# One graph layer on one core: VectorE makes all of y in the attention visits, and ScalarE writes the exponentials straight into PSUM

## The chip, the cores and the metric

The kernel runs on one core of a Trainium2 chip. The metric is the device time of one execution in microseconds (us). A core has five engines with a queue of instructions each: TensorE (PE in the rows; its weight loads are PEld), VectorE (DVE), ScalarE (ACT), GpSimd (POOL) and SyncE (SP). They order their work by semaphores, here called counters, since each counts events up. SBUF is the working memory of 128 partitions; PSUM is the memory that TensorE writes to, in banks of 512 float32 values for each partition.

## The reference, cut to what matters

The layer normalises 6250 nodes of 256 channels, and adds to each node the results of three parts: a graph attention over 200,000 edges, a linear attention ("mix"), and eight experts. Only the graph attention matters here:

```
e      = leaky_relu(a_src[src] + a_dst[dst], 0.2)          # one value an edge and head, 4 heads
e_exp  = exp(e - e_max[dst])                               # e_max: largest e of each destination
alpha  = e_exp / segment_sum(e_exp, dst)[dst]
out    = segment_sum(alpha[:, :, None] * xp[src], dst)     # xp = x @ W, 4 heads of 64
```

The edges are sorted by destination. The kernel sums `e_exp * xp[src]` and `e_exp` together (64 channels and a one for each head, so 4 x 65 = 260 columns) and divides at the end.

## The kernel before, in words

`prepare` projects the nodes and writes a table of 264 columns a node to memory. `attend` is the part that is changed, and `experts` follows it.

In `attend` the edges are in groups of 512, four chunks of 128. GpSimd gathers each chunk's 128 rows of the table into a ring `xg` of 16 groups, with one indirect DMA a chunk (L746, 1564 of them). Groups are read in *visits*: one visit adds one group's edges to one block of 128 destinations. There are 439 visits, in 55 *steps* of eight (the last has seven).

A step goes like this. ScalarE copies the source scores out of the ring. TensorE, VectorE and ScalarE find the running maximum of each destination, and TensorE looks up for each edge the maximum and the destination's score (L1036, counter `looked_up`). VectorE makes the scores `sc` in four instructions (L1268 to L1274), ScalarE takes their exponentials into `w` (L897), and VectorE copies `w` into a PSUM bank as `w_v` (L1278). ScalarE has by then also made `fo`, by which old sums are scaled down (L893), and VectorE copies it into the same bank as `fo_v` (L1276). That bank, `ps_v`, holds also the numbers 0 to 127 that VectorE compares with to build the one-hot matrices `hot` (L1149).

Then come the eight visits. For visit v:

- VectorE multiplies three of the four chunks of the group by their weights: `y` (L1285, 128x780). ScalarE makes the fourth chunk in four instructions, one a head (L905, 128x65 each). Both wait until TensorE has done visit v-2, since `y` has two buffers.
- ScalarE widens the one-hot matrix to float32 (`hotw`, L964).
- TensorE multiplies the two (L1053): eight matrix multiplications a visit. It waits for `y_done` (VectorE's count) before the first chunk and for `y_done_act` (ScalarE's) before the fourth, and its last one counts up `y_summed`.
- VectorE scales the destination block's old sums (L1422) and adds TensorE's product (L1427), the add of visit v-1 after the y of visit v.

Between the y of visit 1 and the sum of visit 0 VectorE builds two parts of the next step's `hot`.

What sets the order around the change: every engine's code is written out step by step, so its order is fixed. GpSimd frees the ring by a table of numbers: before every eight gathers it reads a number and waits until both `y_done` and `y_done_act` have reached it (L737 and L738).

Beside the visits a step carries a part of the mix: steps 0 to 20 the keys of two blocks each (here *key steps*), later steps the queries of one block, or of two in the *double steps*. In a double step ScalarE works on the second block's queries (`fourth`, L946 to L949) between its y of visit 0 and its y of visit 1, and waits for TensorE there.

Of the kernel before, what the change touches and what calls it, by code (L numbers as in the profile page):

```python
# [29 lines left out]
P = 128  # L30
# [5 lines left out]
CH = 4  # L36
# [102 lines left out]
def prepare(nc, io, dr, K):  # L139
# [470 lines left out]
    running_max state_saved old_shifted old_done fold_z fold_leaky fold_arg fold_done hot_turned hot_t_done looked_up score_z score_leaky score_less  # L610
    score_capped weights_done values_copied q_turned q_squared q_fourth mix_products mix_copied hot_widened y_done_act max_joined tail_first tail_second
    tail_third pair_parts max_shifted max_leaky y_done y_summed acc_scaled acc_done asrc_packed iota_set weights_spread fold_spread groups_landed
    k_products k_biased k_squared k_less k_scales k_normed k_sums_done k_sums_added k_columns_added one_set k_rooted kv_products kv_done root_bounded
# [3 lines left out]
def attend(nc, io, dr, K):  # L617


    with ExitStack() as ctx:  # L620
# [25 lines left out]
        sc = m.sb("sc", [P, SV * CH * HEADS])  # L646
        w = m.sb("w", [P, SV * CH, HEADS])
        ps_t, ps_fml, ps_q, ps_v = (m.ps(n, [P, 512]) for n in ("ps_at", "ps_fml", "ps_q", "ps_v"))
# [26 lines left out]
         saved, old1, old_d, z_d, lk_d, fa_d, fo_d, ho_d, ht_d, look_d, s1_d, s2_d, s3_d, s4_d, w_d,  # L675
         vo_d, qt_d, q2_d, q4_d, mix_d, mixc_d, hotw_d, ya_d, msum_d, tp1_d, tp2_d, tp3_d, pp_d, z1_d, lk1_d,
         y_d, py_d, sc_d, acc_d, as_d, iota_d, wv_d, fov_d, landed,
         k_d, kb_d, k2_d, kr1_d, kr_d, kn_d, ka_d, kas_d, col_d, one_d, root_d, kv_d, kvs_d, lim_d, rec_d, kv1_d,
         fq1_d, fq2_d, froot_d, fq3_d, base_d, dg_d) = (K.att[n] for n in ATTEND_COUNTS)
        YV = CH - 1  # L680
        SN, S0, S1, S2 = 1, 1, 1 + HEADS * SV, 1 + 2 * HEADS * SV
# [45 lines left out]
        with nc.Block() as block:  # L727
            @block.gpsimd
            def _(pool):
                def octet(q, o, first):  # L730

                    pool.wait_ge(idx_in[o % IDX], 16 * (o // IDX) + 16)
                    settle(pool, settled)
                    for u in range(min(OCT, NG - o * OCT)):
                        if u % PACE == 0:
                            free = pool.value_load(K.freed[0:1, bass.ds(o * (OCT // PACE) + u // PACE, 1)],
                                                   min_val=ONE, max_val=ONE + NG + NX)  # L737
                            pool.wait_ge(y_d, free)  # L738
                            pool.wait_ge(ya_d, free)
                            settle(pool, settled)  # L740
                        for j in range(CH):
                            if j == CH - 1 and not (first and u == 0):
                                pool.wait_ge(got[(u - 1) % 2], o * (16 * CH * OCT // 2) + 16 * CH * ((u - 1) // 2 + 1))
                                pool.sem_inc(landed, 1)
                            c = u * CH + j
                            pool.indirect_dma_start(  # L746
                                xg[:, q * OCT + u, j, :], None, dr["table"],
                                bass.IndirectOffsetOnAxis(ap=idx[o % IDX][:, c:c + 1], axis=0)).then_inc(got[u % 2], 16)
# [9 lines left out]
            def _(sp):  # L758
# [32 lines left out]
                def body(q, i, n):  # L791
# [12 lines left out]
                    if n(1) == FREE:  # L804
                        sp.wait_ge(mix_out, 16 + 16 * IB)
                        sp.wait_ge(y_d, ONE + FREE * SV)
                        sp.wait_ge(ya_d, ONE + FREE * SV)
                        sp.dma_start(K.t7, dr["mix"][0:IN_, :].rearrange("(j p) c -> p j c", p=P)).then_inc(first_in, 16)
# [19 lines left out]
            def _(act):  # L828
# [28 lines left out]
                def body(q, i, n):  # L857
# [38 lines left out]
                    act.wait_ge(s4_d, ONE + n(1) + 1)  # L896
                    act.activation(w[:], sc[:].rearrange("p (c h) -> p c h", h=HEADS), ACT.Exp).then_inc(w_d, 1)  # L897
                    for v in range(visits_in(n(1))):
                        if v >= 2:
                            widen(v, q, n)  # L900
                        act.wait_ge(w_d, ONE + n(1) + 1)
                        act.wait_ge(py_d, ONE + seen(n(1)) + max(v - 1, 0))
                        for h in range(HEADS):
                            at = slice(h * HC, (h + 1) * HC)
                            mul = act.activation(y[v % 2][:, YV, at],  # L905
                                                 xg[:, bass.ds(slot[v], 1), YV, at].rearrange("p o c -> p (o c)"), ACT.Copy,
                                                 scale=w[:, v * CH + YV, h:h + 1])
                        mul.then_inc(ya_d, 1)
                        if 1 <= v <= 6 and n(1) < NS - 1:
# [67 lines left out]
            def _(pe):  # L977
# [12 lines left out]
                def body(q, i, n):  # L990
# [55 lines left out]
                    for v in range(visits_in(n(1))):  # L1046
# [3 lines left out]
                        for j in range(CH):  # L1050
                            if j == YV:
                                pe.wait_ge(ya_d, ONE + seen(n(1)) + (v + 1))
                            mm = pe.matmul(ps_y[v % 2][:, 0:RW], hotw[v % 2][:, j, :], y[v % 2][:, j, :],  # L1053
                                           start=(j == 0), stop=(j == CH - 1))
# [81 lines left out]
            def _(dve):  # L1136
# [38 lines left out]
                def body(q, i, n):  # L1175
# [86 lines left out]
                    if n(1) < NS - 1:  # L1262
                        build(2, *nxt)
                    dve.wait_ge(look_d, ONE + n(1) + 1)
                    lk = ps_l[:, 0:SV * CH * 2 * HEADS].rearrange("p (v j s) -> p v j s", j=CH, s=2 * HEADS)
# [6 lines left out]
                    dve.tensor_tensor(scv, scv, lk[:, :, :, 0:HEADS], ALU.subtract).then_inc(s3_d, 1)  # L1272
                    dve.wait_ge(s3_d, ONE + n(1) + 1)
                    dve.tensor_scalar(sc[:], sc[:], 0.0, None, ALU.min).then_inc(s4_d, 1)  # L1274
                    dve.wait_ge(fo_d, ONE + n(1) + 1)
                    dve.tensor_copy(fo_v, fo[:]).then_inc(fov_d, 1)  # L1276
                    dve.wait_ge(w_d, ONE + n(1) + 1)
                    dve.tensor_copy(w_v, w[:]).then_inc(wv_d, 1)  # L1278
                    dve.wait_ge(wv_d, ONE + n(1) + 1)
                    dve.wait_ge(fov_d, ONE + n(1) + 1)  # L1280
                    last_visit = visits_in(n(1))
                    for v in range(last_visit + 1):
                        if v < last_visit:
                            dve.wait_ge(py_d, ONE + seen(n(1)) + max(v - 1, 0))
                            dve.tensor_tensor(y[v % 2][:, 0:YV].rearrange("p j (h c) -> p j h c", c=HC),  # L1285
                                              xg[:, bass.ds(slot[v], 1), 0:YV, 0:RW].rearrange("p o j (h c) -> p (o j) h c", c=HC),
                                              bc(w_v[:, v * CH:v * CH + YV, :], 3, HC), ALU.mult).then_inc(y_d, 1)
                        if v == 1 and n(1) < NS - 1:
# [626 lines left out]
```

## Time and profile before

| what | us |
|---|---|
| median of three runs | 4534.25 (4511.57 to 4534.61) |
| the profiled execution | 4508.38, of it the span of the page 4506.5 |
| TensorE busy, its weight loads | 3043.2, 2287.2 |
| VectorE busy | 2269.3 |
| ScalarE busy | 1530.3 |
| GpSimd busy | 1490.1 |

The visits lie between 218 us and 3466 us of the span. In a page's group the number behind the count is the busy time, then the mean of one in ns, and behind the bar the time that the engine sat idle just before, with what ended most of it. "remote" there means a counter that rose long after the instruction that counts it up had ended by the record.

### The profile page before, as it was taken

To read this page: it belongs to the slowest core of one execution; us is meant where nothing else is said; L and a number is where in the kernel's file an instruction comes from. 1 tells how busy PE (TensorE), PEld (TensorE's weight loads), DVE (VectorE), ACT (ScalarE), POOL (GpSimd) and SP (SyncE) were. 2 spreads that over 40 slices of the span, in tenths; PEclk is the share of its full clock that TensorE was granted. 3 is DMA by queue.
4 is the path that set the end of the run, shared out by engine and by line. 5 is a ranking of instruction groups with operands and counts; after the bars stand their busy time and mean duration, and the time that the engine had idled before them with its cause. 6 is when DMAs were issued, how large, how long until landed. Compare 5 with 4: busy or idle time off the path is not lost. (4 is left out here: it accounts for less than half of the span.)

```text
span 4506.5 us, 61863 instructions
## 1 busy us (share of the span) xinstructions
PE 3043.2 (68%) x18584; PEld 2287.2 (51%) x18584; DVE 2269.3 (50%) x6615; ACT 1530.3 (34%) x4018; POOL 1490.1 (33%) x1580
## 2 busy tenths in 40 slices
PE   6345565565555566656665555655557999999999
PEld 5334454454444455545554444544445666666665
DVE  5244454454544444444444454544546666666653
ACT  2123333233333333333333333333334333333333
POOL 2455444445443454443444444344440000000000
PEclk8677766677766777676777777676768999999999
DMA  7232222323222233222333222222223110101100
GB/s 244 82 83 79 76 75 78 81 79 83 74 70 62 75 87 89 80 79 75 81 86 86 74 74 69 68 75 71 77 71 108 30 33 25 33 9 33 32 10 9
DMA packets 208686, 315.91 MB, mean 70 GB/s; under 512 B 84449, under 2 KB 142818, under 8 KB 208226
## 3 DMA queue, kind: packets, MB, share of 16 engines
q0 software_dynamic: 75360, 212.42, 17.8%
q1 hardware_dynamic: 125250, 92.39, 6.9%
q10 hardware_dynamic: 7744, 7.15, 0.5%
q8 instruction: 151, 2.47, 0.2%
q14 instruction: 181, 1.48, 0.1%
HBM read 279.46 MB, written 26.86 MB: 68 GB/s over the span
## 5 line engine op out<-in xcount | busy, mean ns | idle before, releaser
L746 POOL DMA_INDIRECT xg<-edge_table,idx x1564 | 1484.8, 949 | 1825.8 <-ACT y L905 805.2
L1053 PE MATMUL ps_y<-y,hotw 128*128 128x260 f32 x3512 | 1036.1, 460 | 819.8 <-DVE y L1285 634.0
L1053 PEld LDWEIGHTS ps_y<-y,hotw 128*128 128x128 f32 x3512 | 793.1, 233 | 1039.2 <-ACT hotw L964 651.1
L1427 DVE TENSOR_TENSOR acc<-acc,ps_y 128x260 f32 x439 | 186.7, 425 | 1252.6 <-remote 999.2
L964 ACT CAST hotw<-hot 128x512 f32<-128x512 bf16 x439 | 265.8, 620 | 1023.6 <-remote 737.7
L905 ACT ACTIVATE y<-xg,w 128x65 f32 x1756 | 464.3, 337 | 11.3 <-issue 4.2
L855 ACT COPY hot_t<-ps_o 128x1024 bf16<-128x1024 bf16 x220 | 212.9, 1014 | 659.1 <-remote 510.2
L1285 DVE TENSOR_TENSOR y<-xg,ps_v 128x780 f32<-128x780 f32 x439 | 417.1, 961 | 8.8 <-DVE ps_v L1278 0.5
L1803 DVE SCALAR_TENSOR_TENSOR xg<-ps_ye,wts,xg 128x256 f32<-128x256 f32 x392 | 189.7, 484 | 400.5 <-PE ps_ye L1593 400.3
L1593 PE MATMUL ps_ye<-wo,xg 128*128 128x256 f32 x1568 | 352.8, 382 | 0.7 <-DVE xg L1803 0.7
L1583 PE MATMUL ps_h<-xg,w 128*128 128x448 f32 x896 | 348.2, 542 | 1.0 <-issue 0.5
L1583 PE MATMUL ps_h<-tables,w 128*128 128x448 f32 x896 | 345.9, 539 | 0.0
L1636 ACT ACTIVATE tables<-ps_h,bnb,bns 128x448 f32<-128x448 f32 x224 | 162.1, 724 | 494.3 <-PE ps_h L1583 494.3
L1593 PEld LDWEIGHTS ps_ye<-wo,xg 128*128 128x128 f32 x1568 | 280.0, 189 | 81.7 <-DVE xg L1803 13.3
L1149 DVE TENSOR_TENSOR hot<-ps_v,tables 128x1024 bf16<-128x1024 f32 x220 | 263.2, 1217 | 0.0
L1583 PEld LDWEIGHTS ps_h<-tables,w 128*128 128x128 f32 x896 | 170.2, 190 | 166.5 <-issue 124.9
L1583 PEld LDWEIGHTS ps_h<-xg,w 128*128 128x128 f32 x896 | 170.9, 191 | 150.9 <-issue 126.9
L1636 ACT ACTIVATE xg<-ps_h,bnb,bns 128x448 f32<-128x448 f32 x224 | 162.0, 723 | 174.7 <-PE ps_h L1583 174.7
L1422 DVE TENSOR_TENSOR acc<-acc,ps_v 128x260 f32 x439 | 182.8, 416 | 0.1
L1036 PE MATMUL ps_fml<-pair,hot_t 128*128 128x8 bf16 x5280 | 147.4, 175 | 44.5 <-ACT hot_t L855 44.0
L1036 PEld LDWEIGHTS ps_fml<-pair,hot_t 128*128 128x128 bf16 x5280 | 146.8, 101 | 49.2 <-ACT hot_t L855 49.0
L1789 DVE SCALAR_TENSOR_TENSOR xg<-bo,wts,xg 128x256 f32<-128x256 f32 x392 | 160.2, 480 | 3.6
(283 smaller groups left out, 3244.7 us busy)
## 6 DMA issues: line engine op xcount, KB each, us to landing
xg<-edge_table,idx POOLq DMA_INDIRECT x1564
mix_rows<-kk SPq DMA_DIRECT2D x49, 257.0 KB
xg<-mix_rows SPq DMA_DIRECT2D x7, 1799.0 KB, 7.7
xb<-in_xt SPq DMA_DIRECT2D x50, 128.0 KB
xnk<-in_x SPq DMA_DIRECT2D x50, 128.0 KB
x<-in_x SPq DMA_DIRECT2D x7, 896.0 KB, 13.2
xt<-in_xt SPq DMA_DIRECT2D x7, 896.0 KB, 13.1
xb<-in_xt SPq DMA_DIRECT2D x24, 256.0 KB
```

What stands on the lines that cost most here:

```text
L746: pool.indirect_dma_start(xg[:, q * OCT + u, j, :], None, dr["table"], bass.IndirectOffsetOnAxis(ap=idx[o % IDX][:, c:c + 1], axis=0)).the ...
L855: act.copy(hot_t[:, 2 * p:2 * p + 2, :].rearrange("p v n -> p (v n)"), ps_o[p % 2][:]).then_inc(ht_d, 1)
L905: mul = act.activation(y[v % 2][:, YV, at], xg[:, bass.ds(slot[v], 1), YV, at].rearrange("p o c -> p (o c)"), ACT.Copy, scale=w[:, v * CH ...
L964: act.copy(hotw[v % 2][:], hot[q][:, v, :, :]).then_inc(hotw_d, 1)
L1036: mm = pe.matmul(ps_l[:, c * 8:c * 8 + 8], hot_t[:, v, j * P:(j + 1) * P], pair[:, k, :, v], start=(k == 0), stop=(k == 2))
L1053: mm = pe.matmul(ps_y[v % 2][:, 0:RW], hotw[v % 2][:, j, :], y[v % 2][:, j, :], start=(j == 0), stop=(j == CH - 1))
L1149: dve.tensor_tensor(hot[q][:, part * k:(part + 1) * k, :, :].rearrange("p v j n -> p (v j) n"), bc(iota, 1, k * CH), bc(rel, 2, P), ALU.is ...
L1285: dve.tensor_tensor(y[v % 2][:, 0:YV].rearrange("p j (h c) -> p j h c", c=HC), xg[:, bass.ds(slot[v], 1), 0:YV, 0:RW].rearrange("p o j (h ...
L1583: mm = pe.matmul(ps_h[g % 4][:, 0:HN], wl[:, kh, e, mh * P:(mh + 1) * P], src[:, kh, half * HN:(half + 1) * HN], start=(kh == 0), stop=(kh ...
L1593: mm = pe.matmul(ps_y[j % 2][:, 0:D], h2[:, kh, j * P:(j + 1) * P], wo[:, kh, e, :], start=(kh == 0), stop=(kh == 1))
L1636: act.activation((h1, h2)[layer][:, mh, half * HN:(half + 1) * HN], ps_h[g % 4][:, 0:HN], ACT.Relu, bias=K.bnb[:, layer, c:c + 1], scale=K ...
L1803: dve.scalar_tensor_tensor(yb[q][:, j, :], ps_y[j % 2][:, 0:D], wts[q][:, j, e:e + 1], yb[q][:, j, :], ALU.mult, ALU.add).then_inc(S["expe ...
```

## The change

VectorE's y covers all four chunks (128x1040). ScalarE's fourth chunk goes, with its counter `y_done_act` and the three waits for it (TensorE's, GpSimd's, and one of SyncE's near the end). ScalarE writes the exponentials into `w_v` in PSUM itself, and `w` and VectorE's copy go. VectorE's copy of `fo` moves up, ahead of the scores, and with it its wait for `fo`: the last score instruction now waits for that copy, so that VectorE and ScalarE are not in that bank at once.

```diff
@@ act
-                    act.activation(w[:], sc[:].rearrange("p (c h) -> p c h", h=HEADS), ACT.Exp).then_inc(w_d, 1)
+                    act.activation(w_v, sc[:].rearrange("p (c h) -> p c h", h=HEADS), ACT.Exp).then_inc(w_d, 1)
                     for v in range(visits_in(n(1))):
                         if v >= 2:
                             widen(v, q, n)
-                        act.wait_ge(w_d, ONE + n(1) + 1)
-                        act.wait_ge(py_d, ONE + seen(n(1)) + max(v - 1, 0))
-                        for h in range(HEADS):
-                            at = slice(h * HC, (h + 1) * HC)
-                            mul = act.activation(y[v % 2][:, YV, at],
-                                                 xg[:, bass.ds(slot[v], 1), YV, at].rearrange("p o c -> p (o c)"), ACT.Copy,
-                                                 scale=w[:, v * CH + YV, h:h + 1])
-                        mul.then_inc(ya_d, 1)
@@ pool
                             pool.wait_ge(y_d, free)
-                            pool.wait_ge(ya_d, free)
@@ pe
                         for j in range(CH):
-                            if j == YV:
-                                pe.wait_ge(ya_d, ONE + seen(n(1)) + (v + 1))
@@ dve
+                    dve.wait_ge(fo_d, ONE + n(1) + 1)
+                    dve.tensor_copy(fo_v, fo[:]).then_inc(fov_d, 1)
                     dve.wait_ge(look_d, ONE + n(1) + 1)
...
                     dve.wait_ge(s3_d, ONE + n(1) + 1)
+                    dve.wait_ge(fov_d, ONE + n(1) + 1)
                     dve.tensor_scalar(sc[:], sc[:], 0.0, None, ALU.min).then_inc(s4_d, 1)
-                    dve.wait_ge(fo_d, ONE + n(1) + 1)
-                    dve.tensor_copy(fo_v, fo[:]).then_inc(fov_d, 1)
                     dve.wait_ge(w_d, ONE + n(1) + 1)
-                    dve.tensor_copy(w_v, w[:]).then_inc(wv_d, 1)
-                    dve.wait_ge(wv_d, ONE + n(1) + 1)
-                    dve.wait_ge(fov_d, ONE + n(1) + 1)
...
-                            dve.tensor_tensor(y[v % 2][:, 0:YV].rearrange("p j (h c) -> p j h c", c=HC),
-                                              xg[:, bass.ds(slot[v], 1), 0:YV, 0:RW].rearrange("p o j (h c) -> p (o j) h c", c=HC),
-                                              bc(w_v[:, v * CH:v * CH + YV, :], 3, HC), ALU.mult).then_inc(y_d, 1)
+                            dve.tensor_tensor(y[v % 2][:].rearrange("p j (h c) -> p j h c", c=HC),
+                                              xg[:, bass.ds(slot[v], 1), :, 0:RW].rearrange("p o j (h c) -> p (o j) h c", c=HC),
+                                              bc(w_v[:, v * CH:(v + 1) * CH, :], 3, HC), ALU.mult).then_inc(y_d, 1)
```

VectorE's queue in step 0, from the third part of the next `hot` to the first y, before (`ps_v` is the bank of `fo_v` and `w_v`; an ISA row is the register work for the ring's slot):

```order
L1149 TENSOR_TENSOR hot<-ps_v,tables 128x1024
L1268 TENSOR_TENSOR sc<-asrc,ps_fml 128x128
L1270 SCALAR_TENSOR_TENSOR sc<-sc 128x128
L1272 TENSOR_TENSOR sc<-sc,ps_fml 128x128
L1274 TENSOR_SCALAR sc<-sc 128x128
L1276 COPY ps_v<-fo 128x32
L1278 COPY ps_v<-w 128x128
L1285 ISA
L1285 TENSOR_TENSOR y<-xg,ps_v 128x780
```

The same place in VectorE's queue with the change (line numbers are the changed file's):

```order
L1135 TENSOR_TENSOR hot<-ps_v,tables 128x1024
L1251 COPY ps_v<-fo 128x32
L1256 TENSOR_TENSOR sc<-asrc,ps_fml 128x128
L1258 SCALAR_TENSOR_TENSOR sc<-sc 128x128
L1260 TENSOR_TENSOR sc<-sc,ps_fml 128x128
L1263 TENSOR_SCALAR sc<-sc 128x128
L1269 ISA
L1269 TENSOR_TENSOR y<-xg,ps_v 128x1040
```

The copy of `fo` has moved from behind the scores to ahead of them, the copy of `w` is gone, and y is a third longer.

ScalarE's queue in step 0, from `fo` to the widening of visit 2, before (the two y rows stand eight times in a row, four heads of visits 0 and 1):

```order
L893 ACTIVATE fo<-zz 128x32
L832 ACTIVATE dbig<-dlist 32x512
L897 ACTIVATE w<-sc 128x128
L905 ISA
L905 ACTIVATE y<-xg,w 128x65
...
L838 TENSOR_LOAD slot
L964 CAST hotw<-hot 128x512
```

The same place in ScalarE's queue with the change:

```order
L889 ACTIVATE fo<-zz 128x32
L828 ACTIVATE dbig<-dlist 32x512
L893 ACTIVATE ps_v<-sc 128x128
L834 TENSOR_LOAD slot
L952 CAST hotw<-hot 128x512
```

Every y of ScalarE is gone, so between the exponentials and the next step its visits hold the widening and register loads alone, beside what the mix asks for.

## Rows read from the trace of the kernel before

**Rows 1.** Page, costliest groups: the gathers and VectorE's add.

```profile
L746 POOL DMA_INDIRECT xg<-edge_table,idx x1564 | 1484.8, 949 | 1825.8 <-ACT y L905 805.2
...
L1427 DVE TENSOR_TENSOR acc<-acc,ps_y 128x260 f32 x439 | 186.7, 425 | 1252.6 <-remote 999.2
```

**Rows 2.** Waits of GpSimd, 250 to 3400 us: total, times, longest.

```profile
POOL xg L746 <- ACT y L905: 799.8, 68, 31.2
POOL xg L746 <- DVE y L1285: 480.4, 30, 28.5
```

**Rows 3.** Busy time by stretch: length, PE, PEld, DVE, ACT, POOL, PEclk, DMA, GB/s.

```profile
3416.00:3449.00 33.00, 28.09 (x260) 24.09 (x260) 25.40 (x77) 18.91 (x58) 0.00 (x0) 0.86 0.19 65
...
2006.00:2073.00 67.00, 40.98 (x291) 34.79 (x290) 28.29 (x80) 22.74 (x67) 30.24 (x32) 0.65 0.30 82
```

**Rows 4.** Timeline at 2030 us: start, length, instruction, count, idle before and releaser.

```profile
2030.65 0.43 DVE L1427 TENSOR_TENSOR acc<-acc,ps_y 128x260 f32 x1 [13.96 <-remote]
2030.99 0.96 DVE L1285 TENSOR_TENSOR y<-xg,ps_v 128x780 f32<-128x780 f32 x1
2031.16 1.07 ACT L905 ACTIVATE y<-xg,w 128x65 f32 x4
...
2033.00 0.95 POOL L746 DMA_INDIRECT xg<-edge_table,idx  x1 [5.49 <-ACT y L905]
```

**Rows 5.** Timeline at 2275 us, two visits ahead of a gather.

```profile
2275.75 0.96 DVE L1285 TENSOR_TENSOR y<-xg,ps_v 128x780 f32<-128x780 f32 x1
...
2277.42 0.96 DVE L1285 TENSOR_TENSOR y<-xg,ps_v 128x780 f32<-128x780 f32 x1
...
2279.25 0.94 POOL L746 DMA_INDIRECT xg<-edge_table,idx  x1 [7.01 <-ACT y L905]
```

**Rows 6.** Timeline at 2002 to 2006 us, from `fo` to the first y.

```profile
2002.35 0.25 ACT L893 ACTIVATE fo<-zz 128x32 f32<-128x32 f32 x1
...
2003.93 0.38 DVE L1268 TENSOR_TENSOR sc<-asrc,ps_fml 128x128 f32<-128x128 f32 x1
...
2005.26 0.31 ACT L897 ACTIVATE w<-sc 128x128 f32<-128x128 f32 x1 [2.17 <-DVE sc L1274]
2005.60 0.29 DVE L1278 COPY ps_v<-w 128x128 f32<-128x128 f32 x1 [0.27 <-ACT w L897]
...
2006.05 1.84 DVE L1285 TENSOR_TENSOR y<-xg,ps_v 128x780 f32<-128x780 f32 x2
```

**Rows 7.** One line's instructions: ScalarE's squares from PSUM into PSUM.

```profile
L929 ACT ACTIVATE ps_q<-ps_q x41: 368/368/377, 209.3 to 1453.0; 128x256 f32<-128x256 f32 x41
```

**Rows 8.** Timeline at 406 to 411 us, a key step.

```profile
406.56 0.25 ACT L893 ACTIVATE fo<-zz 128x32 f32<-128x32 f32 x1
406.61 0.37 DVE L1268 TENSOR_TENSOR sc<-asrc,ps_fml 128x128 f32<-128x128 f32 x1
...
408.71 1.84 DVE L1285 TENSOR_TENSOR y<-xg,ps_v 128x780 f32<-128x780 f32 x2
...
411.37 0.94 POOL L746 DMA_INDIRECT xg<-edge_table,idx  x1 [17.18 <-DVE y L1285]
```

**Rows 9.** Timeline at 2073 to 2079 us, the start of a double step.

```profile
2072.89 1.84 DVE L1285 TENSOR_TENSOR y<-xg,ps_v 128x780 f32<-128x780 f32 x2
...
2077.31 1.05 ACT L905 ACTIVATE y<-xg,w 128x65 f32 x4
...
2079.14 0.95 POOL L746 DMA_INDIRECT xg<-edge_table,idx  x1 [26.44 <-ACT y L905]
```

**Rows 10.** Timeline at 3422 us, visits after the last gather.

```profile
3422.24 0.42 DVE L1427 TENSOR_TENSOR acc<-acc,ps_y 128x260 f32 x1
3422.58 0.96 DVE L1285 TENSOR_TENSOR y<-xg,ps_v 128x780 f32<-128x780 f32 x1
3423.45 0.42 DVE L1422 TENSOR_TENSOR acc<-acc,ps_v 128x260 f32 x1
...
3423.99 0.43 DVE L1427 TENSOR_TENSOR acc<-acc,ps_y 128x260 f32 x1
```

More of the change, by code:

```diff
@@ L610 @@
     running_max state_saved old_shifted old_done fold_z fold_leaky fold_arg fold_done hot_turned hot_t_done looked_up score_z score_leaky score_less
-    score_capped weights_done values_copied q_turned q_squared q_fourth mix_products mix_copied hot_widened y_done_act max_joined tail_first tail_second
-    tail_third pair_parts max_shifted max_leaky y_done y_summed acc_scaled acc_done asrc_packed iota_set weights_spread fold_spread groups_landed
+    score_capped weights_done values_copied q_turned q_squared q_fourth mix_products mix_copied hot_widened max_joined tail_first tail_second
+    tail_third pair_parts max_shifted max_leaky y_done y_summed acc_scaled acc_done asrc_packed iota_set fold_spread groups_landed
     k_products k_biased k_squared k_less k_scales k_normed k_sums_done k_sums_added k_columns_added one_set k_rooted kv_products kv_done root_bounded
@@ L646, in attend @@
         sc = m.sb("sc", [P, SV * CH * HEADS])
-        w = m.sb("w", [P, SV * CH, HEADS])
         ps_t, ps_fml, ps_q, ps_v = (m.ps(n, [P, 512]) for n in ("ps_at", "ps_fml", "ps_q", "ps_v"))
@@ L675, in attend @@
          saved, old1, old_d, z_d, lk_d, fa_d, fo_d, ho_d, ht_d, look_d, s1_d, s2_d, s3_d, s4_d, w_d,
-         vo_d, qt_d, q2_d, q4_d, mix_d, mixc_d, hotw_d, ya_d, msum_d, tp1_d, tp2_d, tp3_d, pp_d, z1_d, lk1_d,
-         y_d, py_d, sc_d, acc_d, as_d, iota_d, wv_d, fov_d, landed,
+         vo_d, qt_d, q2_d, q4_d, mix_d, mixc_d, hotw_d, msum_d, tp1_d, tp2_d, tp3_d, pp_d, z1_d, lk1_d,
+         y_d, py_d, sc_d, acc_d, as_d, iota_d, fov_d, landed,
          k_d, kb_d, k2_d, kr1_d, kr_d, kn_d, ka_d, kas_d, col_d, one_d, root_d, kv_d, kvs_d, lim_d, rec_d, kv1_d,
          fq1_d, fq2_d, froot_d, fq3_d, base_d, dg_d) = (K.att[n] for n in ATTEND_COUNTS)
-        YV = CH - 1
         SN, S0, S1, S2 = 1, 1, 1 + HEADS * SV, 1 + 2 * HEADS * SV
@@ L806, in body @@
                         sp.wait_ge(y_d, ONE + FREE * SV)
-                        sp.wait_ge(ya_d, ONE + FREE * SV)
                         sp.dma_start(K.t7, dr["mix"][0:IN_, :].rearrange("(j p) c -> p j c", p=P)).then_inc(first_in, 16)
```

## The prediction

> **What bounds the kernel now.** I read the page's costliest groups first. No engine is full: GpSimd, which issues the gathers, sits idle for 1826 us before them, and VectorE's add sits idle for 1253 us, 999 of them for "remote" [rows 1]. That word means that TensorE's product was ready by the record, but its count `y_summed` rose only later. So I looked for what holds the count. The busy time by stretch answers half of it: a step with 32 gathers took 67 us, the step after the last gather 33 us, with nearly the same VectorE and ScalarE time [rows 3]. The timeline answers the rest. The last gather of a run of sixteen ended at 2033.00 - 5.49 = 2027.51, and VectorE's add, 13.96 us late, came at 2030.65, 3.1 us after that end [rows 4]. The other runs of gathers end in the same way. So while gathers are under way TensorE's counts come late, and the visits stand; when they are over the visits go on, and a visit's y frees the ring for the next run. A step is a chain in a ring: a run of gathers, 3.1 us, one or two visits' y, the next run, and then the step's start up to its first y. A longer y costs where it ends GpSimd's wait, and hardly anywhere else. The waits by releaser say whose y that is: ScalarE's 68 times (800 us), VectorE's 30 times (480 us) [rows 2].
>
> I sorted those waits by the visit that ended them, in GpSimd's own timeline. 38 end with the first y behind a run of gathers, as [rows 4]; 8 with the second, as [rows 5]; 19 with the y of a step's visit 0 and 19 with that of visit 1, as [rows 8]; 8 with that of visit 2; and 7 with ScalarE's y of visit 1 in a double step, as [rows 9].
>
> **The change, part by part.** A y of 780 elements takes 0.96 us [rows 4] and an add of 260 takes 0.42 [rows 10], so an element costs 0.54 / 520, a little over a nanosecond, and a y of 1040 takes 0.96 + 0.27 = 1.23 us. In bare proportion it would be 1.28; an add of 260 more at its own price would make it less than 1.38. I take 1.23. The Trainium skill, page "VectorE: DVE Perf Modes", section on the TRN2 errata, gives a float32 tensor_tensor of N elements (N + 151) / 0.96 ns. By it the 780 take 0.97 us, which the row bears out, and the 1040 take 1.24, which would add 1 us or so to the sum below.
>
> Against that, ScalarE's 1.07 us in each visit goes. Where its y was the last one, GpSimd followed 0.77 us behind it (2031.16 + 1.07 = 2032.23, then 2033.00) [rows 4]; behind VectorE's it follows 0.82 us later (408.71 + 1.84 = 410.55, then 411.37) [rows 8].
>
> *First y behind a run.* VectorE's y starts at 2030.99 as before and ends at 2032.22, so the gather goes at 2033.04 in place of 2033.00 [rows 4]. 38 x 0.04 = +1.5 us.
>
> *Second y.* The first ends 0.27 later, so the scaling and the add move too, and the second y starts at about 2277.69 and ends at 2278.92; the gather goes at 2279.74 in place of 2279.25 [rows 5]. 8 x 0.49 = +3.9.
>
> *A step's start.* From the end of the exponentials (2005.26 + 0.31 = 2005.57) to the first y it was 0.48 us, with the copy of `w` between [rows 6]. Without the copy there is the 0.03 that the copy waited, plus register work; I take 0.20, between 0.03 and 0.30, so 0.28 is saved. Exponentials into PSUM are not in the trace. The nearest row, squares of 256 elements from PSUM into PSUM, takes 0.368 [rows 7], against 0.31 for 128 from SBUF to SBUF [rows 6]. I leave 0.31; 0.37 would cost 55 x 0.06 = 3 us, and 0.25 would give as much. The copy of `fo` was free before, since VectorE waited there for ScalarE. Now it is ahead of the scores, and its wait for `fo` with it, and behind it the scores, the exponentials and every y are queued. In later steps `fo` is done at 2002.60, 1.3 us ahead of the scores, which wait for the lookup anyway [rows 6]: the copy costs nothing there. In a key step `fo` ends at 406.81, but the scores began at 406.61 [rows 8]. So VectorE waits 0.23 us and copies, and the scores start at about 406.95, +0.34. The new wait thus eats the saving in the 19 key steps that read alike. With one y of 0.27 more, visit 0's y ends at the old time in later steps and 0.33 later in key steps; visit 1's, 0.26 and 0.60 later. Of the 19 starts that visit 1 ends, 12 are key steps: 12 x 0.60 + 7 x 0.26 = +9.0. Of the 19 that visit 0 ends, 6 are: +2.0. The 8 that visit 2 ends lose some 0.3 each (TensorE's first sum covers the rest): +2.5.
>
> *Double steps.* VectorE's y of visit 1 was ready at 2072.89 + 1.84 = 2074.73, but ScalarE's only at 2078.36, since it worked on the mix first [rows 9]. The gather can go at 2074.73 + 0.26 + 0.82 = 2075.81 in place of 2079.14: 3.3 us sooner, and over the seven, by their own lags, 22 us. I count half. A run of gathers that starts sooner also holds TensorE's counts sooner: a product that today is counted 3.4 us into the run will end 6.7 us into it, and be held, which costs a visit behind the run. -11.
>
> *The other visits.* Behind the last gather a visit took 3423.99 - 3422.24 = 1.75 us, at TensorE's full clock [rows 10]. VectorE's own round was add to y 0.34, y to scaling 0.87, scaling to add 0.42 or more: 1.63. With 0.27 more it is 1.90, so there VectorE is late next, by 0.15 a visit. In the stretch with gathers the granted clock is 0.65 against 0.86 [rows 3]; so behind a stand TensorE runs for a part at the lower of its two levels (1.2 GHz), where a visit takes it longer and covers this. In some 22 steps the end of the visits isn't covered by gathers: 0.35 each, +7.7, and three steps without gathers beside them give +2.5.
>
> Sum: 1.5 + 3.9 + 9.0 + 2.0 + 2.5 - 11 + 10.2 = **+18 us**. It is made against the profiled execution (4508.38 us, its span 4506.5), which is below the lowest of the three runs (4511.57), whose median is 4534.25. The middle of their range is 4523, and I put the sum on that: **4541 us**, which against the median is no change.
>
> **The rivals.**
>
> 1. *VectorE becomes the bound of the visits* (slower). The place is the round of [rows 10], the price 0.15 a visit, up to the whole 0.27. Over all 439 visits that is +66 to +119 us, so 4589 to 4642. It decides once the round of 1.90 us is longer than what else a visit has to wait for. For it: today's round is only 0.12 shorter than TensorE's. Against it: VectorE's add sat idle for 1253 us, 2.9 us a visit [rows 1], and most visits stand behind gathers or at the lower clock.
> 2. *ScalarE's y was what held the gathers* (faster). If the longer y hides behind TensorE's late counts, every release that was ScalarE's falls back to VectorE's old end: 38 x 0.27, 15 x 0.28 or less, and the whole 24 us of the seven lags, about -37 us: 4486. For it: 68 of 98 releases name ScalarE [rows 2]. Against it: in [rows 4] ScalarE's y ends only 0.28 behind VectorE's, and 0.27 of that is the work moved.
> 3. *The chain takes up neither.* The waits of GpSimd are set by the runs of gathers and the 3.1 us behind them, and the 0.3 us at each end are absorbed in what a step's start waits for on TensorE. Then the time stays at about 4523. For it: GpSimd alone is busy for 30 us of such a step's 67, and the 33 us of the step without gathers don't come on top of it as they would in a chain without overlap [rows 3].
> 4. *It doesn't do what it says*: the wait for `fo`, moved ahead, is late in all steps and not only in the key steps, because ScalarE's queue ahead of it has grown. 55 x 0.34 = 19 us, of which 7 are in the sum: 4553. Against it: nothing is added to ScalarE ahead of `fo`.
>
> **How the numbers follow.** My forecast has a chance of 0.50, with its own range of 4518 to 4564, given by the half that I took off the double steps (11 either way) and by visits that slip in front of or behind a run of gathers (about 1.75 us each, some ten of them either way). Rival 1 has 0.15, rival 2 0.15, rival 3 0.15, rival 4 0.05. A change of 0.5%, 23 us, is about what a measurement of this kernel can tell from none, since three runs already lie 23 us apart. Faster than 4511: most of rival 2, a fifth of rival 3 and a little of the forecast, 0.19. Slower than 4557: rival 1, almost a third of the forecast and a half of rival 4, 0.31. The rest, 0.50, is within. The range of 4496 to 4594 leaves out the far half of rival 1 and of rival 2.
>
> **What would show it.** VectorE's y of 1040 at 1.20 to 1.28 us, 439 of them; the 55 copies of `w` gone; the first y about 0.2 us behind the exponentials. In key steps VectorE idle for some 0.2 us ahead of the copy of `fo`, in later steps not. Every release of GpSimd by VectorE, 0.82 us behind its y, and the idle time ahead of the gathers within 40 us of 1826. In the double steps' starts the gathers 3 us sooner behind the y of visit 1, and one more visit of that step late. "Remote" still some 1000 us ahead of VectorE's add. I am wrong if VectorE's add has next to no idle time left in the visits (rival 1), if the waits of GpSimd shrink by over 35 us (rival 2), or if the late counts of TensorE don't go with the gathers after all.

## The result, and the profile after

The changed kernel takes **4458.38 us** (median of 9 runs, 4451.02 to 4477.17) against 4520.96 (10 runs) for the kernel before beside it: a ratio of **0.9864, 95% interval 0.9845 to 0.9883**. The prediction was 4541 us with a range of 4496 to 4594: wrong in its sign. In two later sessions the kernel before took 4470 and 4472 us, and the change gave 0.9935 [0.9911, 0.9959] and 0.9934 [0.9913, 0.9955]. That the change gains is sure; how much differs by session: some 30 us in two, 62 in the first.

The page's costliest groups answer [rows 1] (instructions' count | busy, mean ns | idle before, releaser):

```profile
L743 POOL DMA_INDIRECT xg<-edge_table,idx x1564 | 1489.5, 952 | 1755.4 <-DVE y L1269 1252.9
...
L1411 DVE TENSOR_TENSOR acc<-acc,ps_y 128x260 f32 x439 | 186.7, 425 | 1136.7 <-remote 890.8
...
L1269 DVE TENSOR_TENSOR y<-xg,ps_v 128x1040 f32<-128x1040 f32 x439 | 536.0, 1232 | 26.0 <-ACT ps_v L893 25.8
```

GpSimd's idle time ahead of the gathers fell by 70 us, to 1755, where the prediction had allowed 40 and named over 35 as a sign that it was wrong. VectorE's ahead of its add fell by 116, to 1137, and 891 of that is still "remote". Each y that releases GpSimd is now VectorE's. The long y takes 1.232 us, as the sum had it. (The Trainium skill, page "VectorE: DVE Perf Modes", section on the TRN2 errata, has a formula for a float32 tensor_tensor add that gives 1.241 for 1040 elements; the trace agrees within 1%.)

The start of a key step in the timeline, to be held against [rows 8]:

```profile
401.87 0.25 ACT L889 ACTIVATE fo<-zz 128x32 f32<-128x32 f32 x1
402.15 0.19 DVE L1251 COPY ps_v<-fo 128x32 f32<-128x32 f32 x1 [0.16 <-ACT fo L889]
402.25 0.37 DVE L1256 TENSOR_TENSOR sc<-asrc,ps_fml 128x128 f32<-128x128 f32 x1
403.57 0.28 ACT L893 ACTIVATE ps_v<-sc 128x128 f32<-128x128 f32 x1 [0.96 <-DVE sc L1263]
404.00 2.38 DVE L1269 TENSOR_TENSOR y<-xg,ps_v 128x1040 f32<-128x1040 f32 x2 [0.46 <-ACT ps_v L893]
```

VectorE waits 0.16 us for `fo` (0.23 expected), and the scores start 0.38 us behind the start of `fo` where it was 0.05: +0.33, for +0.34 expected. The first y starts 0.15 us behind the exponentials, and 2.13 us behind `fo` where it was 2.15: the wait has eaten the saving, as foreseen.

The start of a double step, the one of [rows 9], and what follows:

```profile
2045.75 2.39 DVE L1269 TENSOR_TENSOR y<-xg,ps_v 128x1040 f32<-128x1040 f32 x2 [0.46 <-ACT ps_v L893]
2048.92 0.95 POOL L743 DMA_INDIRECT xg<-edge_table,idx  x1 [21.72 <-DVE y L1269]
2049.54 0.46 ACT L937 ACTIVATE kk<-ps_q,rs 128x256 f32<-128x256 f32 x1
...
2063.22 0.43 DVE L1411 TENSOR_TENSOR acc<-acc,ps_y 128x260 f32 x1 [8.60 <-remote]
...
2071.73 0.42 DVE L1411 TENSOR_TENSOR acc<-acc,ps_y 128x260 f32 x1 [6.60 <-remote]
...
2073.67 0.42 DVE L1411 TENSOR_TENSOR acc<-acc,ps_y 128x260 f32 x1
...
2074.09 0.95 POOL L743 DMA_INDIRECT xg<-edge_table,idx  x1 [5.43 <-DVE y L1269]
```

The first gather goes 3.17 us behind the start of the first y, before it was 2079.14 - 2072.89 = 6.25: the 3 us of the forecast, while ScalarE is still at the block's work (its last part starts at 2049.54). And TensorE's counts still come late: one 14 us into the run, the next about 3 us behind its last gather.

The visits behind the last gather, against [rows 10]:

```profile
3363.64 0.42 DVE L1411 TENSOR_TENSOR acc<-acc,ps_y 128x260 f32 x1
3363.99 1.23 DVE L1269 TENSOR_TENSOR y<-xg,ps_v 128x1040 f32<-128x1040 f32 x1
...
3365.59 0.43 DVE L1411 TENSOR_TENSOR acc<-acc,ps_y 128x260 f32 x1
```

A visit takes 1.95 us here (1.75 before), and VectorE's add has no idle time ahead of it: VectorE is the bound now, as rival 1 says. It is so not only at the end. In the double step above, between two runs of gathers, one add follows the other by 2073.67 - 2071.73 = 1.94 us, again with no idle time ahead of it. Worked out from the timelines of three traces of the changed kernel, some 140 of the 439 adds follow the one before in this way, in nearly every step (median 1.94 us; in the two traces of the kernel before some 130, median 1.75 us); about a dozen of them come behind the last gather. The prediction's mean of 2.9 us of idle time a visit hid them.

### The profile page after: what moved, and what is told of

It is laid out like the page before. It is cut to its first block and busy times, and to the rows that moved or that the text cites. A ratio compares the mean times of both kernels' runs of the same rounds, so it can differ in the third digit from the quotient of the medians.

```text
span 4446.3 us, 57910 instructions
## 1 busy us (share of the span) xinstructions
PE 3066.7 (69%) x18584; PEld 2286.9 (51%) x18584; DVE 2372.7 (53%) x6560; ACT 1099.7 (25%) x2262; POOL 1494.7 (34%) x1580
## 3 DMA queue, kind: packets, MB, share of 16 engines
q14 instruction: 150, 1.23, 0.1%
## 5 line engine op out<-in xcount | busy, mean ns | idle before, releaser
L1269 DVE TENSOR_TENSOR y<-xg,ps_v 128x1040 f32<-128x1040 f32 x439 | 536.0, 1232 | 26.0 <-ACT ps_v L893 25.8
L975 PE MATMUL ps_o<-cstb,hot 128*128 128x128 bf16 x1760 | 157.8, 257 | 25.7 <-issue 25.5
L1008 PE MATMUL ps_fml<-tail,hot 128*128 128x13 bf16 x1760 | 55.9, 172 | 155.7 <-DVE tail L1193 143.0
```

The source lines that it names most:

```text
L1269: dve.tensor_tensor(y[v % 2][:].rearrange("p j (h c) -> p j h c", c=HC), xg[:, bass.ds(slot[v], 1), :, 0:RW].rearrange("p o j (h c) -> p ( ...
```

## The experiments

All ratios are to the kernel before in the same session, with 95% intervals.

### Which part of the change gains

**y_alone.** Only the y; the exponentials go to `w` in SBUF, and both copies stay where they were:

```diff
-act.activation(w_v, sc[:]..., ACT.Exp).then_inc(w_d, 1)
+act.activation(w[:], sc[:]..., ACT.Exp).then_inc(w_d, 1)
...
 dve.wait_ge(w_d, ONE + n(1) + 1)
+dve.tensor_copy(w_v, w[:]).then_inc(wv_d, 1)
```

> VectorE makes all four chunks of y as in the changed kernel, but the exponentials go to `w` in SBUF and are copied, and the copy of `fo` stands behind the scores, as before. Theory A (the gain of some 62 us comes from ScalarE's y no longer being the last of its visit): nearly all of it stays, 0.986 to 0.991 of the kernel before, and GpSimd's waits sum to 1300-1325 us (1376 before, 1305 after). Theory C (the gain comes from the shorter start of a step: exponentials straight to PSUM, no copy): 0.998 to 1.004.

Measured: 0.9945 [0.9924, 0.9967], -26 us by the medians, between the ranges of the two theories (after_again, below, shows why: A's had been taken from the first session's 62 us). **start_alone** is the other half:

```diff
-act.activation(w[:], sc[:]..., ACT.Exp).then_inc(w_d, 1)
+act.activation(w_v, sc[:]..., ACT.Exp).then_inc(w_d, 1)
+act.activation(w[:], sc[:]..., ACT.Exp).then_inc(wv_d, 1)
```

> The kernel before with the start of a step alone: exponentials to VectorE's bank first (no copy of `w`) and then once more to SBUF for ScalarE's own y, and the copy of `fo` ahead of the scores. Theory A (the gain is the y's): 0.996 to 1.001, -18 to +4 us (46 releases by a step's first visits, at -0.3 to +0.3 each). Theory C (the gain is the start's): 0.985 to 0.993.

Measured: 1.0013 [0.9996, 1.0030]. The gain is the y's; theory C is out. A small gain of the start could still hide behind the second exponential that this kernel pays ahead of ScalarE's own y; but y_alone, without the new start, gains as much as the whole change does (0.9935, next), within their intervals.

**after_again** and **before_again** set the measure for these:

> The changed kernel itself once more, beside the runs of the kernel before on the same chip: on the chip of the first four experiments the kernel before took 4476 us, 45 less than beside the first timing of the change. If the change is worth the same everywhere: 0.984 to 0.989 again. If part of the 62 us belonged to that chip's timing (which late count meets which run of gathers): 0.991 to 0.997, level with VectorE's y alone (0.9945).

> The kernel before itself, for a second trace of it: 0.997 to 1.003. If its waits of GpSimd (1376 us in the first trace) fall to 1330 or so while the time falls to some 4475, the first trace stood in the upper part of what this kernel does by itself, and stretches must be compared within one session.

Measured: 0.9935 [0.9911, 0.9959], and 1.0007 [0.9993, 1.0021] for the kernel before against itself. In its new trace GpSimd's two waits of [rows 2] sum to 1262 us (1280 in the first) for a span of 4488.5, so the first trace was not far off for waits.

### Which steps gain

**double_only** and **others_only** use the long y in the 16 double steps, or in the other 39; the split y stays in the rest, and all copies:

```diff
+def whole(s):
+    return len(mixes(s)) == 2        # others_only: != 2
...
+YD = CH if whole(n(1)) else YV
-y[v % 2][:, 0:YV]
+y[v % 2][:, 0:YD]
```

> The kernel before, with the one VectorE instruction for y in the 16 double steps alone; elsewhere the split y, and all copies, stay. There ScalarE adds the 8 counts of such a step at once, in one 1-element copy. Theory A (ScalarE worked on `fourth` of the second block ahead of its y of visit 1): the stretch of the double steps gets 35 to 45 us shorter (43 in the changed kernel), 0.990 to 0.993 of before. Rival B (each visit gains alike because ScalarE's queue is free): 16 of 55 steps, so about -18 us, 0.996.

> The kernel before, with the one VectorE instruction for y in all steps but the 16 double ones (39 steps); in the double steps the split y stays. Theory A: 0.997 to 1.002. Rival B (each visit gains alike): -44 of -62 us or 39/55 of what the whole y gives, 0.990 to 0.996. My prediction's own terms for these steps (+1.5, +3.9, +11 or so, +10): 1.004 to 1.006.

Measured: double_only 0.9950 [0.9933, 0.9968], -23 us; others_only 1.0023 [1.0008, 1.0037], +11 us. double_only's interval holds rival B's 0.996 too, but others_only doesn't: rival B is out, the visits don't gain alike. Outside the double steps the long y loses, by less than the prediction's terms. The two parts sum to -12 us, y_alone had -26; the intervals just allow it. The traces place the gain likewise (first y to first y, worked out from the timelines): the 16 double steps take 976 and 967 us together in the two traces of the kernel before, 933, 912 and 933 in three of the changed one; the 21 key steps 1306 and 1310, then 1295, 1295 and 1280; the single steps 894 and 884, then 882, 880 and 878. One trace of a kernel can differ from the next by some 20 us here.

**fourth_later** takes nothing off ScalarE and moves the block's work behind its y of visit 1:

```diff
-if len(blocks) == 2 and v == 0:
+if len(blocks) == 2 and v == 1:
     fourth(blocks[1])
...
-if len(blocks) == 2 and v == 1:
+if len(blocks) == 2 and v == 2:
     mix(blocks[1])
```

> The kernel before with one move: in a double step ScalarE works on `fourth` of the second block behind its y of visit 1, not between visits 0 and 1 (TensorE's `mix` of that block one visit later). Nothing is taken off ScalarE. Theory A: the starts that visit 1 ends lose their 3 to 4 us lag, 20 to 40 us in all, 0.991 to 0.996 of before. Rival B (what counts is ScalarE's work as such): 0.998 to 1.004.

Measured: 0.9965 [0.9951, 0.9978], -16 us. The same start in its timeline:

```profile
2051.43 2.03 ACT L905 ACTIVATE y<-xg,w 128x65 f32 x8
2051.78 1.84 DVE L1285 TENSOR_TENSOR y<-xg,ps_v 128x780 f32<-128x780 f32 x2
2054.44 0.94 POOL L746 DMA_INDIRECT xg<-edge_table,idx  x1 [20.99 <-DVE y L1285]
```

The gather goes 2.66 us behind the first y (6.25 before), with ScalarE as busy as ever. So the late y of visit 1 did cost, and another order of two pieces of work gives it back. Whether the 3 us are gained whole is seen in the lengths of the eight double steps whose first gather came over 5 us behind the first y (the prediction's seven, and step 36, where the wait is for visit 2 and stays; from first y to first y, worked out from the timelines): together 466 and 462 us in the two traces of the kernel before, 446 here, 443 and 434 in the changed kernel. It isn't 3 us each. Between before_again and after_again steps 28, 30 and 37 (counted from 0) go from 61.7, 59.3 and 61.4 to 53.5, 53.9 and 52.3 us, and the other five lose 5 us together. In step 28 the late start let 24 gathers go in one run, and the step's last visit, held, came 39.9 us behind the first; with the early start the run breaks after 16, the pause of 4 us lets the visits go, and it comes at 30.5.

**mix_later** moves the block's work still further back in the changed kernel (`fourth` to visit 4, `mix` behind visit 5, the copy to visit 7):

> The changed kernel, with the second block's work of a double step moved back: ScalarE's `fourth` from between visits 0 and 1 to visit 4, TensorE's `mix` from behind visit 1 to behind visit 5, the copy to visit 7. In the traces the y of visit 4 starts 18.6 us behind that of visit 0 in double steps (median), 9.9 in single ones: TensorE does the mix ahead of visit 2, and the gathers begin before visit 2 is counted. Theory M (that is what the double steps still pay): visit 4 at about 10 us, the stretch of the double steps 25 to 50 us shorter, 5 to 11 thousandths under the changed kernel. Rival: the block's work is only moved to the step's end and the gathers hold the visits anyway: within 10 us of the changed kernel.

Measured: 0.9934 [0.9911, 0.9957], equal to the changed kernel beside it (**after_third**). The y of visit 4 does come sooner, 11.2 us behind the first (18.0 in after_third, medians), and the double steps stay at 934 us together (933). The rival holds.

> The changed kernel a third time, as the measure for the three kernels that are built on it. The first session gave 0.9864, the second 0.9935, with intervals that don't meet. If the size of the gain goes with the chip, a value anywhere from 0.985 to 0.995; if the first was an outlier, 0.991 to 0.996.

Measured: 0.9934 [0.9913, 0.9955]; the changed kernel's median in that session is 4439.26 us.

### What a longer y costs, and what ScalarE's y had cost

**y_longer** puts 0.285 us of VectorE work ahead of each y; **y_short** leaves the fourth chunk out, so it sums three quarters of the edges and its output is not the layer's:

```diff
+dve.tensor_tensor(more[:, v % 2, :], cst, cst, ALU.mult)         # y_longer
 dve.tensor_tensor(y[v % 2][:]..., ALU.mult)
...
-dve.tensor_tensor(y[v % 2][:]...                                  # y_short
+dve.tensor_tensor(y[v % 2][:, 0:CH - 1]...
```

> The changed kernel, with one more VectorE instruction of 128 elements (some 0.28 us) into a scratch ahead of every y, so that each y ends that much later: the cost of a longer y by itself. By the prediction's terms (0.27 us more cost 1.5 + 3.9 + 13.5 + 10.2 = 29 us): 25 to 35 us over the changed kernel. Theory H (TensorE's late counts come when they come, so a y that ends 0.3 us later mostly still meets the same one): 0 to 12 us over it. Rival 1 of the prediction (VectorE bounds the visits): 70 to 120 us over it.

> The changed kernel with VectorE's y cut back to three of the four chunks (0.96 us); the fourth chunk is left out, its buffer is zero. ScalarE makes no y. If a longer y costs as y_longer says (about 25 us for 0.28) also below its length: 20 to 30 us under the changed kernel, 0.987 to 0.989 of before, which then is what ScalarE's y had cost altogether. If the cost only sets in above 1.23 us: within 10 us of the changed kernel, 0.991 to 0.995.

Measured: y_longer 0.9985 [0.9968, 1.0003], 27 us over after_third. y_short 0.9832 [0.9806, 0.9857], -71 us; against 0.9934 that is 0.0102 of 4477, 46 us under the changed kernel. VectorE's groups of lines, of y_longer first (busy, mean ns | idle before):

```profile
L1271 DVE TENSOR_TENSOR more<-cst 128x128 f32<-128x128 f32 x439 | 125.3, 285 | 19.2 <-ACT ps_v L894 19.1
...
L1414 DVE TENSOR_TENSOR acc<-acc,ps_y 128x260 f32 x439 | 186.5, 425 | 1068.0 <-remote 852.5 <-PE ps_y L1040 123.1 <-issue 80.6
```

And of y_short:

```profile
L1271 DVE TENSOR_TENSOR y<-xg,ps_v 128x780 f32<-128x780 f32 x439 | 416.7, 960 | 25.9 <-ACT ps_v L893 25.4
...
L1413 DVE TENSOR_TENSOR acc<-acc,ps_y 128x260 f32 x439 | 186.6, 425 | 1222.9 <-remote 960.0 <-PE ps_y L1039 178.2 <-issue 73.6
```

VectorE's longer work eats idle time ahead of its add (1223, then 1137, then 1068 us at 0.96, 1.23 and 1.52 us), and yet part of it is paid. So 0.27 to 0.28 us more cost 27 to 46 us (each some 10 either way by the intervals), theory H is out, and so is rival 1's 70 or more. The visits that follow one another at once give a price of this size by themselves. Their median is 1.75 us in y_short (some 130 of them), 1.94 in the changed kernel (some 140) and 2.14 in y_longer (some 150), so as an estimate 0.19 to 0.20 us for each of 130 to 140 is 25 to 28 us. That each of them is paid in full, and that the 439 VectorE instructions which y_longer adds cost nothing by their number, isn't tested. The expectation's 25 to 35 had been put together wrongly: in the prediction's own sum 1.5 and 3.9 were already net of ScalarE's y. A y that only gets longer costs by its counts 38 x 0.27 + 8 x 0.54 + 19 x 0.27 + 19 x 0.54 + 8 x 0.54 + 10.2 = 44.5 us, about what y_short gives; it leaves these visits out and prices releases in their place. On the other side, without ScalarE's y and with VectorE's at its old length the kernel is 71 to 75 us faster.

### Whether GpSimd's waits are the chain

**pause** and **pause_three** make GpSimd wait for one and for three visits more ahead of each 8 gathers:

```diff
-..., 1.0, float(ONE), ALU.mult, ALU.add)        # the table `freed`
+..., 1.0, float(ONE + 1), ALU.mult, ALU.add)    # pause_three: ONE + 3
```

> The changed kernel, with each number in the table `freed` one higher: GpSimd waits for the y of one visit more before each 8 gathers than the ring needs. If the waits of GpSimd are the chain (the prediction): each of some 110 waits gets a visit, 1.9 us or more, longer: 150 us or more over the changed kernel, 1.025 or more of before. Theory P (while GpSimd pauses the held visits go, and visits that a longer run would have held come before it): from 40 us over it to somewhat faster.

> The changed kernel with the table `freed` three visits higher in place of one. If GpSimd's waits are slack because the visits of a pause must go in some pause anyway: 0.993 to 1.000 of before. If one visit was hidden only by the late counts that come in pairs, and the ring's depth is needed: two visits more for each of some 110 waits, 1.9 us each, some 400 us over, 1.05 or more.

Measured: pause 0.9944 [0.9925, 0.9962], pause_three 0.9931 [0.9906, 0.9957]: neither differs from the changed kernel (0.9934, 0.9935). GpSimd's waits (total us, times, longest), in after_third, pause and pause_three:

```profile
POOL xg L743 <- DVE y L1269: 1236.4, 97, 51.7
```
```profile
POOL xg L743 <- DVE y L1269: 1227.7, 90, 56.7
```
```profile
POOL xg L743 <- DVE y L1269: 1256.8, 89, 62.1
```

Three visits more in each wait, and the waits' sum grows by 20 us where 400 had been the price; half of the 20 lies in the longest wait (51.7, then 62.1 us), which comes once, behind the first fill of the ring. By the timelines each 8 gathers of pause_three do start 2.9 visits later than in after_third (mean). A visit that goes in one pause need not go in the next: the wait is moved, not added. So a release that comes later by whole visits, the same in each wait, costs nothing. That is not the same as visits that each take longer: those did cost (y_longer), and this test says nothing of them.

### Whether ScalarE's time or its instructions count

**dummy_scalar** puts four idle ScalarE instructions back into each visit of the changed kernel, **wide_dummy** one that is as long as the four; **dummy_again** repeats the first:

```diff
 widen(v, q, n)
+for h in range(HEADS):                       # dummy_scalar: 128x65, four times
+    act.activation(idle[...], cst, ACT.Copy, scale=...)
...
+act.activation(idle[...], cst, ACT.Copy, scale=...)     # wide_dummy: 128x896, once
```

> The changed kernel, with four ScalarE instructions of the old y's shape put back into each visit where they stood, writing a scratch that nobody reads: ScalarE is as busy as before and widens `hot` as late as before, but neither TensorE nor GpSimd waits for them. Theory A (what counted were the waits for ScalarE's y): it keeps the gain, 0.986 to 0.991 of the kernel before. Rival B (what counted was ScalarE's queue: `hot` widened sooner, fewer instructions): back to 0.995 to 1.002.

> The changed kernel with one ScalarE instruction of some 1.05 us in each visit, where the four of dummy_scalar stood (together as long), into a scratch that nobody reads. If ScalarE's time ahead of the next widening of `hot` is what cost dummy_scalar 20 us: 0.996 to 1.000 of before, as there. If the number of ScalarE's instructions is: 0.991 to 0.995, as the changed kernel.

> The kernel of dummy_scalar once more, beside the two below: 0.997 to 1.000 if its loss against the changed kernel (0.993) is real; 0.991 to 0.995 if it was chance.

Measured: dummy_scalar 0.9981 [0.9967, 0.9995], dummy_again 0.9991 [0.9977, 1.0005], wide_dummy 0.9931 [0.9911, 0.9951]. ScalarE's groups, of dummy_scalar and then of wide_dummy:

```profile
L902 ACT ACTIVATE idle<-cst 128x65 f32<-128x65 f32 x1756 | 463.1, 337 | 1.9
```
```profile
L901 ACT ACTIVATE idle<-cst 128x896 bf16<-128x896 f32 x439 | 455.9, 1038 | 6.4 <-ACT idle L901 0.4
```

The same busy time in the same place: in one piece it costs nothing, in four pieces it takes back nearly the whole gain. dummy_scalar's theory A is out. Rival B's two parts come apart: the widening of `hot` starts 0.55 us ahead of the start of its visit's y in dummy_scalar as in the changed kernel (0.36 before; medians from the timelines), so it is not that. The kernel also bounds what the waits for ScalarE's y had cost. It pays the longer y (27 to 46 us) and keeps as many ScalarE instructions as the kernel before, and stands 2 to 8 us under it; so that nobody waits for ScalarE's y must be worth some 29 to 54 us. **scalar_counts** adds as many instructions that only raise a count, **sync_counts** the same on SyncE:

```diff
+for k in range(4):                 # per visit; sync_counts: 32 per step, on SyncE
+    act.sem_inc(ya_d, 1)
```

> The changed kernel with four more ScalarE instructions in each visit (1756 in all, as many as dummy_scalar adds), each only raising a count that nobody waits for. If the number of ScalarE's instructions is what costs: 0.997 to 1.000 of before, as dummy_scalar. If not: 0.991 to 0.995, as the changed kernel.

> The changed kernel with 32 such instructions in each step in SyncE's program (1760 in all). If what costs is that instructions are loaded at all, whatever engine they are for: 0.997 to 1.000 of before. If only ScalarE's own count, or neither: 0.991 to 0.995.

Measured, in the session of dummy_again (the kernel before at 4514 us): scalar_counts 0.9966 [0.9954, 0.9978], sync_counts 0.9930 [0.9908, 0.9953]. The intervals of the two don't meet: as many instructions cost 19 us more in ScalarE's program than in SyncE's (4498.57 and 4479.86 us), and dummy_again stands 32 us above sync_counts (4511.91). So the number of ScalarE's instructions costs, and not their time. One thing isn't separated: SyncE's stand together at one place of a step, ScalarE's in each visit. Both kernels load as many instructions: the page's instruction queue q14 has 163 and 164 packets (150 in the changed kernel). sync_counts reads like the changed kernel in other sessions; but that kernel wasn't run in this one, where the kernel before is 40 us slower, so whether SyncE's instructions cost anything stays open. So does the mechanism behind ScalarE's.

## Why the prediction was wrong, point by point

1. *What holds the visits.* Right: "remote" is still 891 us, and TensorE's counts still come late while gathers run.
2. *The chain.* Wrong, and it is the step on which the rest stood: "A longer y costs where it ends GpSimd's wait, and hardly anywhere else." pause_three asks three visits more of each such wait, at no cost. A row that names the releaser of a wait doesn't say that the wait is on the path. The other half was in the same rows: a run of gathers holds the visits, so a run that starts later holds them later. And a longer y does cost elsewhere: in the some 140 visits that follow one another at once, which went from 1.75 to 1.94 us. The prediction saw this round [rows 10], but held that the lower clock behind a stand covers it and gave it 10.2 us; the estimate above is 25 to 28.
3. *The longer y.* Its length (1.23 us) was right. Its price as hidden in the sum, 44.5 us, lies at the upper end of what the runs gave (27 to 46). That a count by releases came so near is luck, after point 2.
4. *ScalarE's y gone.* This is the mis-sized term. In the sum of +18 it stands, together with the step's start, at 18 - 44.5 = -26 us; y_short puts it at -71 to -75, and that is what turned the sign. Three parts of it:
   - The double steps: -11 was the full 22, halved. fourth_later alone gives -16, double_only -23 with the longer y already paid. The halving was wrong, and so was the 3 us for each of seven: three of these steps gained 5 to 9 us each, where the sooner start broke the run of 24 gathers that had held the step's end, and the others some 1 us.
   - ScalarE's 1756 instructions: not in the prediction at all. It read the 1.07 us at the releases only, where 0.27 of 0.28 us was "the work moved". Four more in each visit cost 19 to 32 us against sync_counts in one session (scalar_counts, dummy_again), and dummy_scalar 22 us against wide_dummy, whatever they do.
   - Some 30 us remain (71 less 16 and 19 to 32). dummy_scalar's 29 to 54 us for all waits together leaves room for them as other waits for ScalarE's y; but no run lifts those alone, and in the traces of the kernel before GpSimd's waits name ScalarE's y and none of TensorE's does. Their cause stays open.
5. *The step's start.* Right as far as seen: start_alone, with its second exponential, is within its interval of no change, and the key step shows the wait of 0.16 us and the +0.33. The exponentials to PSUM take 0.281 us, 0.03 less than to SBUF [rows 6] and not up to 0.06 more: 55 x 0.03 = 1.5 us. (The Trainium skill, page "ScalarE: Activation LUTs", section "Step-by-step: what each stage is for", has ScalarE's writes to PSUM as the faster ones; the trace agrees.)
6. *The rivals.* Rival 2 had the sign, and 4486 was the nearest number. Its reason, that ScalarE's y held the gathers, is borne out only for the double steps' starts; it had no price for the number of instructions, and that the sum came near is in part luck. Rival 1 is true of about a third of the visits, at 0.19 us each, and not of all 439. Rival 3 is right that GpSimd takes up a later release (pause_three), but the time didn't stay. Rival 4 didn't come: the wait for `fo` stands in the key steps, and later in step 21 and the last step alone.

## What to carry to other kernels

Before a wait is priced as the chain, ask what the waiting engine holds up while it runs: if others can only go in its pauses, a longer pause is not lost time, and lengthening the wait on purpose is a cheap test (of a late release, not of slower work). Look at how often an engine has no idle time, and not only at its mean idle time: VectorE's 2.9 us a visit hid the visits that it bounds. An engine that is busy for a third of the span, as ScalarE was, can cost by the number of its instructions; try the same work in one piece before its time is blamed. Where a chain is a ring, a shift of 3 us is not worth 3 us: it is worth whether one more piece of work fits ahead of the next hold, here 8 us in three steps and 1 in five.

## What the runs showed that was not expected

- The same code differs by session, each on a chip of its own as far as recorded: the kernel before has medians of 4470, 4472, 4476 and 4477 us in four, 4514 and 4521 in two others. What differs in the traces is how many of TensorE's counts rise while a run of gathers is under way (over 6 us into it and ahead of its last gather's end, worked out from the counts' times): dummy_scalar 62 for a time of 4452 us, the same kernel in the session of 4514 us 46 for 4513; the kernel before 58 for 4508 and 64 for 4490; the changed one 65, 66 and 74 for 4428, 4448 and 4423. Within each kernel the shortest time goes with the most such counts. The numbers are rough, as the traces hold the times of only 355 to 378 of the 439 counts, and that one causes the other isn't shown. What lets a count through in mid-run was not found.
- A ScalarE instruction that only raises a count cost some 11 ns (19 us over 1756) against the same instruction on SyncE, though ScalarE stood idle for most of the span.
